# Operands of two of the head pairs by DMA in place of 0/1 matmuls, three small jobs on other engines, and new orders of work

## What was changed

Pairs 0 and 1 alone are still gathered by 0/1 matmuls (`SELECTED = 2`); for pairs 2 and 3 twelve DMA transfers (step `early`) carry the rows from `parts[0]` into `fq` and `fk`, and the columns of the first q and k weights are permuted on the host so that each pair's rows lie where such a transfer can take them. Both copies of a gathered pair but the first `fq` are made by ScalarE, as are the copies of the head attention's products (`mpv`), which VectorE made before. The two updates of the tied rows (`tied[:, 1, :]`) move from VectorE's front to GpSimd, ahead of its reorder of q. The orders of all five engines are other ones: among other things GpSimd's second `zero` stands after the first low part and `cTones`, and the last `pv` after the output projection `wo`. Lines with only "..." stand for what is left out.

```diff
...
+SELECTED = 2
...
 ORDER = {
     "sp": """
-        stack ebload rows stack mark stack*2 vstore heads rows heads*3 vstore vrel*2 rows vrel*2 xagain mrow rows
-        oback*2
+        early*2 stack*2 rows stack mark ebload stack heads*2 rows vstore heads vstore heads vrel*3 rows mrow vrel
+        rows oback*2 xagain
         """,
     "pe": """
-        sel:2 sel:0 max:b max:a v:1 v:2 max:b v:0 max:a max:b v:1 max:a qk:2 max:b max:a sel:0 lat:1 sel:2 sel:2
-        sel:1 qk:0 maxT:1 max:b max:a mq:2 mk:1 max:b max:a mq:1 max:b st:a max:b st:a moe:2 st:a st:b pv st:a mv:0
-        mv:1 st:b max:a pv max:b st:a pv maxT:0 st:b max:a mk:0 max:b max:a moe:0 max:b max:a moe:2 st:b max:a pv
-        st:b max:a gateT:0 st:b max:a moe:2 max:b max:a maxT:1 moe:2 max:b max:a moe:2 st:b max:a pv st:b st:a pv
-        ms:0b st:a pv ms:0a st:b moe:2 ms:0b moe:2 max:a attnT:0 ms:1b pv st:a moe:1 mrow:2 max:b max:a attnT:0
-        moe:2 moe:1 moe:0 mst:1b moe:0 st:a st:b mpv:1 mpv:2 mst:0a moe:2 maxT:0 st:b st:a mpv:1 pv mpv:2 mst:0b
-        moe:2 st:a mpv:0 mst:1b mpv:0 pv pv st:a mpv:0 mpv:1 st:b st:a moe:2 st:b st:a pv st:b eb:0 attnT:1 pv st:a
-        eb:2 st:b pv st:a st:b onorm:0 onorm:1 pv pv wo:2 wo:0 wo:1 wo:2 attnT:0
+        v:2 max:b max:a v:0 max:b sel:1 sel:2 max:a v:1 max:b qk:2 max:a max:b v:0 qk:1 max:a max:b lat:2 maxT:0
+        max:a max:b mq:0 max:a max:b mq:0 max:a max:b moe:0 st:a st:b mv:2 st:a st:b pv st:a mk:1 st:b pv max:a st:b
+        pv maxT:2 st:a max:b mv:1 mk:2 max:a max:b moe:2 max:a max:b moe:0 max:a st:b st:a max:b pv max:a max:b
+        gateT:2 moe:1 st:a max:b moe:0 st:a max:b pv maxT:1 st:a max:b moe:0 st:a max:b pv ms:1a st:b pv ms:1b st:a
+        moe:0 ms:1a moe:0 ms:1b st:a pv attnT:1 max:a max:b mrow:2 moe:1 moe:2 moe:0 st:a mst:1b moe:0 moe:1 mpv:2
+        mpv:0 st:a mst:1b moe:0 attnT:1 st:a max:b mpv:2 mpv:0 pv mst:1a st:b moe:0 mpv:1 maxT:2 st:a mpv:0 mst:1b
+        st:a pv pv mpv:1 mpv:2 moe:0 st:b st:a st:b eb:1 pv eb:2 st:a st:b st:a pv attnT:0 st:b onorm:1 onorm:2 pv
+        pv st:a st:b wo:0 wo:1 wo:2 wo:0 pv attnT:1
         """,
     "act": """
-        sel high v*2 high*3 v*2 high qk lat sel*2 high*2 qk high mk mq st*2 gexp mq st*6 mk moe*2 st moe st*2 moe*2
-        av gateT st*4 moe st moe*2 av st mst*2 st*2 mst*2 st*2 mst*2 st mst*2 st*4 av st*6 oparts z*3 av z
+        v high*2 sel*2 high v*2 high qk high v high qk high*2 lat mq*2 st*2 gexp st*4 mk st*2 mk moe*2 st*2 moe
+        gateT moe st av st moe st*3 moe st moe st av moe st mst*2 mpv*2 st mst*2 st mpv*2 mst*2 st mpv st mst*2
+        mpv*3 st*4 av st*3 z*2 st oparts z st*2 av z
         """,
     "dve": """
-        sel max*3 v max v max*2 v*2 max qk low*2 lat sel max sel maxT max*5 qk choose max choose mv max*2 maxT max*7
-        mv max*6 gateT maxT ms*6 max ms*2 attnT mrow moe attnT max moe*3 max moe mpv*2 moe maxT mpv*2 moe mpv*4 orec
-        moe eb attnT eb z*3 onorm*2 oparts u*2 wo u wo*3 mix attnT z u mix
+        v max*4 low*2 max v*2 max*2 qk v max*2 maxT max*6 lat qk choose mv choose max maxT max*6 mv max*6 maxT gateT
+        max ms*8 attnT mrow max*2 moe*6 attnT max moe maxT moe eb*2 z orec attnT z*2 onorm*2 oparts u*3 wo*4 mix
+        attnT z u mix
         """,
     "pool": """
-        zero*2 cTones plow*6 add vones ebparts add reorder*2 add*4 picks
+        zero plow cTones zero plow*2 vones plow*3 ebparts add picks reorder*2 add*5
         """,
 }


-FIRST = {"sel": 2, "qk": 2, ("dve", "moe"): 8, ("act", "sel"): 3}
-STRIDE = {("act", "sel"): 2, ("dve", "sel"): 2}
+FIRST = {"sel": 2, "qk": 2, ("dve", "moe"): 8}
+STRIDE = {}

...
                 to, rows = ((fq, Q_PART), (fk, K_PART))[n % 2]
                 sp.wait_ge(S["qk_lo_done" if lows else "qk_hi_done"], which + 1)
                 if which == 3 and not lows:
-                    sp.wait_ge(S["sel_done"], 2 * FIRST_PAIRS)
+                    sp.wait_ge(S["sel_done"], 2 * SELECTED)
                 for r, part in enumerate(rows):
                     if part == lows:
                         for y in range(2):
...
                 name, k = op
                 if name == "mark":
                     sp.wait_ge(S["ones_done"], 1)
-                    sp.wait_ge(S["sel_done"], 2 * FIRST_PAIRS)
+                    sp.wait_ge(S["sel_done"], 2 * SELECTED)
                     for y in range(2):
                         row = 64 * y + DATA
-                        sp.dma_start(fk[row:row + 2, FIRST_PAIRS:PAIRS, :].bitcast(F32), ones[0:16, :]).then_inc(S["marked_fk"], 16)
+                        sp.dma_start(fk[row:row + 2, SELECTED:PAIRS, :].bitcast(F32), ones[0:24, :]).then_inc(S["marked_fk"], 16)
+                if name == "early":
+
+                    to, rows = ((fq, Q_PART), (fk, K_PART))[k]
+                    sp.wait_ge(S["qk_lo_done"], k + 1)
+                    for r, part in enumerate(rows):
+                        for y in range(2):
+                            first = 64 * y + DH * r
+                            sp.dma_start(to[first:first + DH, SELECTED:FIRST_PAIRS, :].bitcast(F32),
+                                         parts[0][64 * y + 32:64 * y + 64, k, part, :]).then_inc(early_stacked, 16)
                 if name == "stack":
                     stack(k)
                 if name == "ebload":
...

             def max_scores(m):
                 j, qt = m // 4, m % 4
-                if j < FIRST_PAIRS:
+                if j < SELECTED:
                     pe.wait_ge(S["fq_done"], j + 1)
                     pe.wait_ge(S["fk_done"], j + 1)
+                elif m == 4 * SELECTED:
+                    pe.wait_ge(early_stacked, 16 * 12)
                 elif m == 4 * FIRST_PAIRS:
                     pe.wait_ge(stacked, 16 * 12)

...
                     exponential(k)
                 if name == "sel" and k % 2:
                     fk_out(k // 2, short(op))
+                if name == "sel" and k % 2 == 0:
+                    act.wait_ge(S["sel_done"], k + 1)
+                    act.activation(fq[:, k // 2, :], short(op), ACT.Copy).then_inc(S["fq_done"], 1)
                 if name in ("mq", "mk"):
                     n = k if name == "mq" else k + 2
                     act.wait_ge(S["mq_done" if name == "mq" else "mk_done"], k + 1)
...
                         act.wait_ge(S["mstack_q"], 16 * 8)
                         act.wait_ge(S["mstack_k"], 16 * 8)
                     act.activation(mp[:, k % 2, :].rearrange("p (y n) -> p y n", y=2), quadrant_halves((name, k // 2))[k % 2], ACT.Exp, scale=DH ** -0.5).then_inc(S["mexp_done"], 1)
+                if name == "mpv":
+                    act.wait_ge(S["mpv_done"], k + 1)
+                    if k == 0:
+                        act.wait_ge(stacked, 16 * 12)
+                    act.activation(oun[:, :, :, 2 * k:2 * k + 2].rearrange("p h t b -> p b h t"),
+                                    short(op)[:, 0:2 * P].rearrange("p (b h t) -> p b h t", b=2, h=H), ACT.Copy).then_inc(S["oun_done"], 1)
                 if name == "av":
                     act.wait_ge(S["av_done"], 4 * (k + 1))
                     if k == 0:
...
                 dve.memset(select.bitcast(F32), 0.0).then_inc(S["select_zeroed"], 1)
                 dve.wait_ge(S["select_zeroed"], 1)
                 dve.wait_ge(S["ident_done"], 1)
-                by_pair = ident[:].rearrange("p (y d j) -> p j y d", y=2, j=FIRST_PAIRS)
+                by_pair = ident[:].rearrange("p (y a d j) -> p a j y d", y=2, a=2, j=SELECTED)[:, 0]
                 for which, rows in enumerate((Q_PART, K_PART)):
                     for r, part in enumerate(rows):
-                        to = select[:, 2 * which + part, :, :].rearrange("p j (y r d) -> p j y r d", y=2, d=DH)[:, :, :, r, :]
+                        to = select[:, 2 * which + part, 0:SELECTED, :].rearrange("p j (y r d) -> p j y r d", y=2, d=DH)[:, :, :, r, :]
                         dve.tensor_copy(to, by_pair).then_inc(S["select_done"], 1)
                 dve.tensor_reduce(ones_row[:, 0:1], ident[:].rearrange("p (y n) -> p y n", y=2)[:, :, DATA:DATA + 2], mybir.AxisListType.XY,
                                   ALU.add).then_inc(S["ones_row_done"], 1)
...
                     n = slice(2 * P * i, 2 * P * i + 2 * P)
                     dve.tensor_tensor(xT_lo[:, :, n], p_work[:, i, :].rearrange("p (c n) -> p c n", c=CH), xT_hi[:, :, n].bitcast(F32),
                                       ALU.subtract).then_inc(S["xlo_done"], 1)
-                dve.wait_ge(S["tied_done"], 1)
-                dve.wait_ge(S["tied_step"], 2)
-                dve.tensor_scalar(tied[:, 1, :], tied[:, 0, :], ones_row[:, 1:2], FAR, ALU.subtract, ALU.mult).then_inc(S["tied_step"], 1)
-                dve.wait_ge(S["tied_step"], 3)
-                dve.tensor_scalar(tied[:, 1, :], tied[:, 1, :], ones_row[:, 2:3], None, ALU.add).then_inc(S["tied_done"], 1)
                 dve.wait_ge(S["cols_loaded"], 16)
                 for i in range(2):
```

(34 more changed lines are left out.)

## What the kernel has to compute

```python
def _L0_attn_ref(x, Wq, bq, Wdown, bdown, Wup, bup, Wout, bout):   # B, T, D = 8, 512, 256; H, Dh = 16, 16
    q = x @ Wq + bq
    kv = (x @ Wdown + bdown) @ Wup + bup                            # latent width 64
    k, v = jnp.split(kv.reshape(B, T, H, 2 * Dh), 2, axis=-1)
    q, k = apply_rope(q.reshape(B, T, H, Dh)), apply_rope(k)
    att = jnp.einsum('bthd,btgd->bthg', q, k) / jnp.sqrt(jnp.float32(Dh))   # over the heads of one token
    att = jax.nn.softmax(att, axis=-1)
    out = jnp.einsum('bthg,btgd->bthd', att, v).reshape(B, T, D)
    return out @ Wout + bout

def _L0_ffn_ref(x, W_qkv, b_qkv, W_gate, b_gate, W_experts, b_experts):     # E = 8, top 2
    q, k, v = (x @ W_qkv + b_qkv).reshape(B, S, 3, H, hd) split on axis 2
    attn = jax.nn.softmax(jnp.einsum('bqhd,bkhd->bhqk', q, k) / jnp.sqrt(hd), axis=-1)
    attn_out = jnp.einsum('bhqk,bkhd->bqhd', attn, v).reshape(B, S, D)
    gate = jax.nn.softmax(x @ W_gate + b_gate, axis=-1)
    top_g, top_i = jax.lax.top_k(gate, 2)
    combine = jnp.sum(jax.nn.one_hot(top_i, E) * top_g[..., None], axis=2)
    expert_out = jnp.einsum('bsd,edf->bsef', x, W_experts) + b_experts
    return attn_out + jnp.einsum('bsef,bse->bsf', expert_out, combine)

xn = _layernorm(x)
return x + _L0_attn_ref(xn, ...) * _silu(_L0_ffn_ref(xn, ...))
```

## Where the time went without the edit

| | before |
|---|---|
| time, median of 3 runs | 139.71 us (139.5 to 147.81) |
| the profiled execution | 139.63 us, span 137.9 us on its slowest core (133.2 to 137.9) |
| busy share: TensorE, VectorE, ScalarE, GpSimd | 88%, 74%, 53%, 36% |
| chain of waits, by engine | TensorE 70%, VectorE 16%, ScalarE 6%, issue 4% |
| granted TensorE clock, 10-15, 15-20, 20-25, 25-30 us | 1.00, 0.65, 0.67, 1.00 |
| last matmul of the first q and k products (L440) ends | 14.07 us |
| high parts of these (ScalarE L646, two of 0.69 us) | 12.78 to 13.47 and 14.11 to 14.80 us |
| copies of the head attention's products (VectorE L910) | 8 of 593 ns on average, 98.2 to 113.5 us |
| DMA issues of 4 at one line of the sync engine (L354) | 2.62 us together |
| DMA from issue to landing, `fq` and `fk` stacks | 4.3 and 4.6 us |

### Its profile

The page is one execution under the profiler, slowest core; times in us unless marked ns, Lnnn a source line. Parts: engine busy times, 40 slices in busy tenths (PEclk is TensorE's granted clock), DMA queues, the critical chain, the costliest instruction groups (busy, mean ns, idle before and its releaser), DMA issues.

```text
span 137.9 us, 2521 instructions; the slowest of 8 cores (133.2 to 137.9 us)
## 1 busy us (share of the span) xinstructions
PE 121.9 (88%) x943; PEld 73.8 (54%) x943; DVE 102.2 (74%) x175; ACT 72.9 (53%) x103; POOL 49.9 (36%) x50
## 2 busy tenths in 40 slices
PE   5999199997997999999999999999999999998900
PEld 5977067665663443634544475686667644342800
DVE  6969937799999877978785879997543430788692
ACT  3094114753854958455475542404786588889010
POOL 3238932291393000199999535720000000000050
PEclk9999856999999999999999999999999999999997
DMA  3899940007208843133243052500000000550004
GB/s 117 186 209 316 335 173 5 2 0 133 22 8 148 127 83 111 42 97 98 73 43 39 11 48 28 154 10 0 5 0 8 1 5 7 71 84 2 0 0 152
DMA packets 17794, 10.18 MB, mean 74 GB/s; under 512 B 10061, under 2 KB 15606, under 8 KB 17782
## 3 DMA queue, kind: packets, MB, share of 16 engines
q1 hardware_dynamic: 17782, 10.03, 32.9%
HBM read 5.66 MB, written 1.05 MB: 49 GB/s over the span
## 4 chain that ended last, share of the span: by engine, by line
PE 70%; DVE 16%; ACT 6%; issue 4%; DMA 1%; SPq 1%; DVEq 0%; ACTq 0%
PE p_work L440 28%; PE p_av L625 9%; PE p_score L487 8%; PE p_score L497 7%; PE p_work L475 4%; PE p_work L570 3%; PE p_work L583 3%; PE p_work L594 3%; DVE parts L767 3%; DVE negmax L862 2%; ACT x_in L652 2%; ACT stage L679 1%; PE p_work L609 1%; DMA stage<-parts 1%; DVE fk L778 1%
## 5 line engine op out<-in xcount | busy, mean ns | idle before, releaser
L862 DVE TENSOR_REDUCE negmax<-p_score 128x2 f32<-128x1024 f32 x32 | 38.4, 1221 | 6.3 <-PE p_score L487 5.9
L679 ACT ACTIVATE stage<-p_score 128x1024 f32<-128x1024 f32 x32 | 32.0, 1024 | 15.0 <-PE p_score L497 13.8
L1011 POOL TENSOR_TENSOR w_lo<-stage,w_hi 128x1024 fp32r<-128x1024 f32 (+3 forms) x8 | 14.2, 1793 | 15.1 <-ACT w_hi L642 15.1
L440 PE MATMUL p_work<-w_hi,xT_hi 128*128 128x512 f32 (+1 forms) x40 | 17.0, 425 | 0.2
L1114 POOL TENSOR_TENSOR acc<-acc,scaled 128x768 f32<-128x768 f32 x1 | 1.8, 1800 | 41.4 <-DVE scaled L993 41.4
L625 PE MATMUL p_av<-stage,v_one 128*17 128x512 f32 x128 | 16.4, 596 | 0.0
L487 PE MATMUL p_score<-fk,fq 48*128 48x512 f32 x64 | 14.6, 491 | 1.1 <-DVE negmax L862 0.8
L440 PE MATMUL p_work<-w_lo,xT_hi 128*128 128x512 f32 (+1 forms) x40 | 15.2, 380 | 0.0
L1100 POOL TENSOR_TENSOR acc<-acc,scaled 128x512 f32<-128x512 f32 x6 | 7.7, 1285 | 20.5 <-ACT scaled L727 20.5
L440 PE MATMUL p_work<-w_hi,xT_lo 128*128 128x512 f32 (+1 forms) x40 | 15.1, 376 | 0.0
L497 PE MATMUL p_score<-fq,fk 50*128 50x512 f32 x64 | 14.8, 485 | 0.2 <-ACT stage L679 0.2
(11 more groups left out here) (153 smaller groups left out, 234.9 us busy)
## 6 DMA issues: line engine op xcount, KB each, us to landing
stage<-in_w SPq DMA_DIRECT2D x4, 512.0 KB, 10.2
stage<-in_w SPq DMA_DIRECT2D x5, 256.0 KB, 7.7
fq<-parts SPq DMA_DIRECT2D x6, 128.0 KB, 4.3
fk<-parts SPq DMA_DIRECT2D x6, 128.0 KB, 4.6
x_in<-in_x SPq DMA_DIRECT2D x2, 256.0 KB, 3.6
v_dram<-x_in SPq DMA_DIRECT2D x4, 128.0 KB
mq_by_head<-stage SPq DMA_DIRECT2D x8, 64.0 KB, 2.7
mk_by_head<-stage SPq DMA_DIRECT2D x8, 64.0 KB, 2.6
```

The lines of the kernel that those rows point to most:

```text
L440: last = pe.matmul(to, xs(c)[i], ws(c)[j], start=(c == 0 and n == 0), stop=(c == CH - 1 and n == 2))
L679: act.activation(probs[:, j % 2, 2 * jj:2 * jj + 2, :], scores(("st", n))[:, :, :], ACT.Exp, scale=DH ** -0.5).then_inc(S["exp_done"], 1)
L862: dve.tensor_reduce(negmax[:, g % 2, first::8], scores(("max", m))[:, :, :], AX, ALU.max, negate=True).then_inc(S["max_done"], 1)
L1011: pool.tensor_tensor(piece(w_lo, name), piece(stage, name), piece(w_hi, name).bitcast(F32), ALU.subtract).then_inc(w_split[name][1], 1)
```

## Expected

It took the start as bound by a stalled VectorE and nearly everything after by TensorE. Its terms, 139.7 - 2.9 - 1.5 - 2.4 - 1 + 1, gave 132.9, set to 133.5 us for later waits; range 130.5 to 137.2.

## Measured

New time over old: 0.973, so faster.

The changed kernel takes 135.96 us (135.91 to 136.18, 4 runs) against 139.85 us for the kernel before beside it. The ratio is 0.973, 95% interval 0.971 to 0.976; it leaves out one run of the kernel before, 147.81 us, which fell in a slower state of the chip.

A forecast was written before the change was run, and what follows sets the result against it.

The forecast's parts named there:

- The stall and the clock: In the front: selections start nearly 3 us earlier (2.9 in the sum), and 1 to 2 us of cut clock return (1.5).
- The selections: Four of eight selections on TensorE go: 2.4 us of matmuls saved, and about 1 us of waits for their copies.
- The transfers land in time: Twelve small transfers, issued from 14.5 us, land near 27 us, just in time for pair 2's first read near 28.
- The tail: Eight copies pass from VectorE to ScalarE; 1 us charged in the tail, where exponentials already hold TensorE up.
- some of the early gain will be lost to later waits: Last step, no place named: later waits raise the forecast from the sum of 132.9 us to 133.5 us.
- wanted only at the reorder: The tied rows move to GpSimd, needed there only at the reorder; the sum has no charge for this.
- The sum without later waits: Whole kernel: 139.7 - 2.9 - 1.5 - 2.4 - 1 + 1 = 132.9 us, before the allowance for later waits.

## Afterwards

### Why the prediction was right in direction and range, and 2.5 us too low

**The main cause.** The change is faster mainly because VectorE no longer stalls in the front. On six of eight cores the kernel before lost 3.1 us of TensorE's time there to a VectorE update of 128x8 numbers that could not run while GpSimd worked without a gap: it began at 12.25 us and ended at 16.98, with the second of two memsets; with GpSimd's order alone changed it ended at 13.49 us, with GpSimd's last operation there. Moving the two updates to GpSimd, and nothing else, took 138.97 us to 136.72 us, 1.9% (interval 0.8 to 2.9%), where the whole change took 2.7% (139.85 to 135.96 us). The Trainium skill, "SBUF — State Buffer", section "Who interferes with whom", says that VectorE and GpSimd have one pair of ports in common, that a VectorE operation of the kind of this update can lock it or be locked out, and that the second one to issue blocks until the first is done. The traces agree as to the kind: the update took 0.23 us where it got in and up to 4.8 us where it did not, while the low parts, with one operand in PSUM, ran in 0.75 us beside the memsets, as that section has it for operations with at most one SBUF input outside the two-port modes. They differ in one point, and there the measurement decides: the update waited for three GpSimd operations that followed without a gap, not for the first alone.

**The stall and the clock.** Predicted: the first selection nearly 3 us earlier, and 1 to 2 us of the cut clock back. Measured: 17.15 to 14.35 us, and no cut in the front. The clock was worth as much as that or more: of the cores of the kernel before that stalled alike, those that kept their clock spanned 135.3 to 135.5 us, two with a short cut 136.7 and 136.8, and the one at half clock until about 23 us 137.9. Since the slowest core sets the time, one core's bad luck is the kernel's time.

**The selections.** Predicted: 2.4 us of matmuls and 1 us of waits for their copies saved. This term was too large. With the selections replaced by transfers in the old orders the kernel took 140.14 us against 138.97, and together with the moved tied rows it took 136.7 us, the same as with these alone. On cores that neither stall nor lose clock the saving was about 1 us: 132.0 and 132.1 us against 133.2 with the tied rows on VectorE, 132.7 and 133.3 against 134.1 to 134.5 with them on GpSimd. The rest is missing because the four selections had filled a gap: without them TensorE waited 2.1 us for the row maxima near 30 us, on every core. The slowest cores then lost the saving too, as with the tied rows moved six of eight ran at half clock for some microseconds behind this wait. With the whole change the cores that keep their clock span 131.5 to 132.1 us. How much of this further 1 us the new orders and ScalarE's copies each give was not taken apart. The transfers land in time, as predicted: TensorE waits for none.

**The tail.** Predicted: 1 us for the copies on ScalarE. TensorE stood 1.8 us for exponentials ahead of its transposed scores, at 112 and 116 us, where it had stood 0.2 us: somewhat more than charged. Whether the copies or the new orders cause this wait was not tried.

**The step that failed** most is the last one, "some of the early gain will be lost to later waits", sized at 0.6 us, together with the reading that the tied rows cost nothing on GpSimd because they are wanted only at the reorder. GpSimd's work up to the reorder is itself a chain that TensorE ends on. The picks (0/1 tables for a later normalisation), the tied rows (0.7 us) and two reorders of 5.5 us ran one behind the other there; TensorE waited 1.3 us for them on every core, and on one core the clock fell to half from 70 to 77 us, which put that core at 134.2 us and the others at 131.5 to 132.1. In each of the four runs timed one core lay at 134.2 to 134.5 us with a mean clock of 0.965; the one traced shows it at this place. With the reorders started earlier no core waited for them or lost clock there, and the kernel took 132.75 us; with the tied rows back on VectorE it took 133.38 us. The kernel before took 138.97 and 139.44 us beside these two, and 139.85 beside the change, so the later loss was some 3 us and not 0.6: about 1 us on every core, and 2 us or more of clock on the slowest. The tied rows cost something in the old orders as well: with them moved alone TensorE waited 0.8 to 0.9 us for the reorder on all eight cores, where it had waited on none. There the front gave more than this took. In the new orders, which leave one memset in place of two behind the update, the move cost some 2.5 us more than it won.

**Where luck helped.** The sum without later waits, 132.9 us, lies next to the 132.75 us of the change with earlier reorders, but its terms do not: the selections gave about 1 us and not 3.4 in the old orders, and the further 1 us of the whole change was no term of the sum.

### What to carry to other kernels

Read all cores, not only the slowest: of eight cores with one program, two that happened not to stall showed what the stall cost, and one that lost its clock showed why the gain stopped short. A job moved off a critical engine is free only if the engine that takes it has no chain of its own that the critical one ends on; follow that engine forward to who waits for it. Work dropped from the bottleneck engine is worth less than its own time where it filled a wait: 3.4 us of work and waits dropped here gave about 1 us. And a wait of a microsecond or two may cost as much again in clock, on the one core that sets the time.

### What the runs showed of the hardware

After an idle time of the same length TensorE's granted clock fell to half (1.2 in place of 2.4 GHz) on some cores and stayed at full on others. After 3.1 us, in the kernel before, it fell on three of the six cores that stalled; after 2.05 to 2.08 us, with the transfers and the moved tied rows in the old orders, on six of eight; after 1.40 to 1.46 us, with the memsets later, on three of eight; after 1.27 to 1.35 us, in the changed kernel, on one of eight (about 7 us at half clock, some 2.5 us of time). It fell even where the last idle time had been 0.8 us, on one core of eight in the kernel before (core 3, timeline and windows below) and on one with the tied rows moved alone; the seven others had the same wait and kept their clock. What decides between cores with the same wait stays open.

```profile
38.79 0.50 PE L487 MATMUL p_score<-fk,fq 48*128 48x512 f32 x2 [0.81 <-DVE negmax L862]
```

```profile
40.00:42.00 2.00, 2.00 (x8) 1.17 (x8) 1.85 (x9) 1.41 (x3) 0.00 (x0) 0.59 0.65 129
42.00:44.00 2.00, 2.00 (x12) 0.38 (x12) 1.42 (x13) 1.41 (x2) 0.00 (x0) 0.56 1.07 128
```

The held VectorE update did not get in between GpSimd operations that followed without a gap: it waited for one low part and two memsets in a row, 4.73 us. On two cores it took 0.23 us at the seam between two low parts all the same (core 3 of the kernel before, whose two low parts together took 2.79 us and not 2.60, and one core of the change with the tied rows back on VectorE); why there was not tried.
